# Scan of a Mamba layer: the products with C of four of sixteen states moved from VectorE to ScalarE copies and TensorE products with diagonal tables

### Which function is being tuned?

```python
def step(h, inp):
    ut, dt, bt, ct = inp
    dA = jnp.exp(dt[..., None] * A)
    h = dA * h + (dt * ut)[..., None] * bt[:, :, None, :]
    y = jnp.sum(h * ct[:, :, None, :], axis=-1)
    return (h, y)
...
y = out_y[:, 0] + inv_y[:, 0] + wh_y + invwh_y
```

### What was edited?

For the states 9 to 12 VectorE makes no product. ScalarE copies `states` into the `prod` slot as it is, after the exponential of unit 4n + 3 (VectorE's product came after the recurrence of unit 4n + 1). TensorE multiplies such a slot, block by block, with a diagonal matrix that holds C, in place of a transpose with the identity. The diagonal tables (two images, four states, 512 KB each) lie in DRAM: they are wiped in the stage before the scan, their diagonals are filled in the first tile, and each tile loads four of them into two SBUF buffers. The units at which TensorE adds the products up, and two of the ScalarE units, are shifted.

```diff
+BY_TABLE = (9, 10, 11, 12)
...
     with ExitStack() as ctx:
         a = Stage(nc, ctx, "pin")
...
+        blank = a.sb("blank", [P, BLANK])
...
+            sp.wait_ge(blanked, 1)
+            for i in range(tables.shape[0]):
+                sp.dma_start(tables[i].rearrange("p (r c) -> p r c", c=BLANK),
+                             blank[:].unsqueeze(1).to_broadcast([P, L // BLANK, BLANK])).then_inc(wiped, 16)
...
+            v.memset(blank[:], 0.0).then_inc(blanked, 1)
...
     STEPS_AT = (2, 6, 10, 14)
     RAW_AT = (6, 10, 14, 18)
     DECAY_AT = (8, 16, 24, 28)
-    PLUS_AT = (12, 20, 26, 34)
+    PLUS_AT = (12, 20, 26, 36)
     LOG_AT = (22, 22, 38, 38)
     DELTA_AT = (26, 34, 42, 50)
     ADD_AT = (18, 26, 34, 42)
     SKIP_AT = 50
-    PRODUCTS_AT = {51: (0, 1), 52: (2, 3), 53: (4, 5), 54: (6, 7), 55: (8, 9), 56: (10,), 57: (11,), 58: (12,), 59: (13,),
-                   61: (14,)}
+    PRODUCTS_AT = {50: (0,), 51: (1, 2), 52: (3, 4), 53: (5,), 54: (6, 7), 55: (8,), 56: (9,), 57: (10,), 58: (11,),
+                   60: (12,), 61: (13, 14)}
     EVACUATE_AT = 4
-    A_AT = 54
+    A_AT = 55
     DIAG_AT = 40
...
+        table = a.sb("table", [P, 2, L])
...
+            def fill_diagonal(b, i):
+
+                whole = tables[b * len(BY_TABLE) + i].rearrange("p c -> (p c)")
+                row = xdbl_dram[RK + NS + BY_TABLE[i], b, :]
+                sp.dma_start(bass.AP(whole.tensor, whole.offset, [[L + 1, P], [P, BLOCKS]]),
+                             bass.AP(row.tensor, row.offset, [[1, P], [P, BLOCKS]]),
+                             allow_slow_non_contiguous=True).then_inc(diagonals, 16)
+
+            def load_table(r):
+                b = place(r // len(BY_TABLE))[0]
+                sp.dma_start(table[:, r % 2], tables[b * len(BY_TABLE) + r % len(BY_TABLE)]) \
+                    .then_inc(table_loaded[r % 2], 16)
...
+                    if t == 0 and 4 <= n < 4 + len(BY_TABLE):
+                        for b in range(NB):
+                            fill_diagonal(b, n - 4)
+                    if n == 12:
+                        if t == 0:
+                            sp.wait_ge(diagonals, 16 * NB * len(BY_TABLE))
+                        for i in range(2):
+                            if t or i:
+                                sp.wait_ge(p_done, t * NS + (BY_TABLE[i - 2] - NS + 1 + ADDED + 1))
+                            load_table(t * len(BY_TABLE) + i)
...
+                for i in range(2, len(BY_TABLE)):
+                    sp.wait_ge(p_done, t * NS + (BY_TABLE[i - 2] + 1 + ADDED + 1))
+                    load_table(t * len(BY_TABLE) + i)
...
+            def multiply(n, t):
+                i = BY_TABLE.index(n)
+                pe.wait_ge(table_loaded[i % 2], t * (8 * len(BY_TABLE)) + 16 * (i // 2 + 1))
+                for m in range(BLOCKS):
+                    mm = pe.matmul(ysum[:, m * P:(m + 1) * P], prod[:, n % PR, m * P:(m + 1) * P],
+                                   table[:, i % 2, m * P:(m + 1) * P], start=False, stop=False, skip_group_check=True)
+                mm.then_inc(p_done, 1)
...
                         for m in PRODUCTS_AT.get(i, ()):
-                            add_product(m, False)
+                            if m in BY_TABLE:
+                                multiply(m, t)
+                            else:
+                                add_product(m, False)
...
                         act.activation(dA[i % 2][:], delta[:, s, k], ACT.Exp,
                                        scale=a_par[:, s, k * NS + n:k * NS + n + 1]).then_inc(exp_ready, 1)
+                        if k == 3 and n - 1 in BY_TABLE:
+
+                            act.wait_ge(h_used, t * U + (NK * n + USED))
+                            act.wait_ge(p_done, t * NS + (slot_freed(n - 1) + 2 + ADDED))
+                            act.activation(prod[:, (n - 1) % PR], states[:], ACT.Identity).then_inc(c_done, 1)
...
                             recur(i, k, t * U + i)
-                            if k == 1:
+                            if k == 1 and n - 1 not in BY_TABLE:
```

More of the change, by code:

```diff
@@ L160, in _, with scan_inputs @@
             mm.then_inc(spread, 1)
-def scan_inputs(nc, sems, xn, w_in, w_xproj, taps, xc_dram, z_dram, xdbl_dram):
+def scan_inputs(nc, sems, xn, w_in, w_xproj, taps, xc_dram, z_dram, xdbl_dram, tables):
+    BLANK = 512
     with ExitStack() as ctx:
@@ L181, in scan_inputs @@
         x_stored = [sems(f"pin_x_stored{i}") for i in range(NB)]
-        projected, evacuated, tapped, conv_done, xc_ready, tile_done, zeroed, xd_ready, xd_stored = (
-            sems(f"pin_{n}") for n in ("projected", "evacuated", "tapped", "conv_done", "xc_ready",
-                                       "tile_done", "zeroed", "xd_ready", "xd_stored"))
+        projected, evacuated, tapped, conv_done, xc_ready, tile_done, zeroed, xd_ready, xd_stored, blanked, wiped = (
+            sems(f"pin_{n}") for n in ("projected", "evacuated", "tapped", "conv_done", "xc_ready", "tile_done", "zeroed",
+                                       "xd_ready", "xd_stored", "blanked", "wiped"))
         block = ctx.enter_context(nc.Block())
@@ L223, in _ @@
             sp.wait_ge(xd_stored, 16)
+            sp.wait_ge(wiped, 16 * tables.shape[0])
         @block.tensor
@@ L314, in _, with scan @@
                                                        tapped if t < 8 else conv_done, 1)
-def scan(nc, sems, ident_in, w_dt, params, xc_dram, xdbl_dram, y_dram):
+def scan(nc, sems, ident_in, w_dt, params, xc_dram, xdbl_dram, tables, y_dram):
     U = NK * NS
@@ L351, in scan, with slot_freed @@
     ADDED = NS
+    def slot_freed(n):
+        return n - PR if n >= PR else n - (NS - PR) if n < NS - PR else n - NS
     def turned(ap):
@@ L392, in scan @@
         b_loaded = [sems(f"scan_b_loaded{i}") for i in range(2)]
+        table_loaded = [sems(f"scan_table_loaded{i}") for i in range(2)]
         (wiped, cleared, const_loaded, steps_loaded, c_loaded, c_turned, c_ready, dts_ready, raw, decayed, plus_one, logged,
          summed, delta_ready, dtu_ready, exp_ready, g_ready, scanned, turned_back, h_used, c_done, p_done, d_ready, skipped,
-         a_made, y_evac, y_stored) = (
+         a_made, y_evac, y_stored, diagonals) = (
              sems(f"scan_{n}") for n in ("wiped", "cleared", "const_loaded", "steps_loaded", "c_loaded", "c_turned", "c_ready",
@@ L398, in scan @@
                                          "dtu_ready", "exp_ready", "g_ready", "scanned", "turned_back", "h_used",
-                                         "c_done", "p_done", "d_ready", "skipped", "a_made", "y_evac", "y_stored"))
+                                         "c_done", "p_done", "d_ready", "skipped", "a_made", "y_evac", "y_stored",
+                                         "diagonals"))
         block = ctx.enter_context(nc.Block())
@@ L718, in times_c @@
                                 c.unsqueeze(2).to_broadcast([P, BLOCKS, P]), ALU.mult).then_inc(c_done, 1)
-            def slot_freed(n):
-                return n - PR if n >= PR else n - (NS - PR) if n < NS - PR else n - NS
             v.memset(wdt[:].rearrange("p k d -> p (k d)"), 0.0).then_inc(wiped, 1)
@@ L1903, in build @@
     y_dram = dram("y_dram", [NB * JT + 1, P, L])
+    tables = dram("tables", [NB * len(BY_TABLE), P, L])
     H1, H3 = 12, 8
@@ L1921, in build @@
         group_norm(nc, sems, "gn0", xn, xn, gn_in, gn_out, load=x)
-        scan_inputs(nc, sems, xn, w_in, w_xproj, taps, xc_dram, z_dram, xdbl_dram.rearrange("r b l -> r (b l)"))
-    scan(nc, sems, ident, w_dt, params, xc_dram, xdbl_dram, y_dram)
+        scan_inputs(nc, sems, xn, w_in, w_xproj, taps, xc_dram, z_dram, xdbl_dram.rearrange("r b l -> r (b l)"), tables)
+    scan(nc, sems, ident, w_dt, params, xc_dram, xdbl_dram, tables, y_dram)
     with nc.sbuf_tensor("xr", [P, CT, NB, L], F32) as xr, nc.sbuf_tensor("coef", [P, H1 * NB], F32) as coef, \
```

### Where does the old version spend its time?

The page is one execution under the profiler, slowest core; times in us unless marked ns, Lnnn a source line. Parts: engine busy times, 40 slices in busy tenths (PEclk is TensorE's granted clock), DMA queues, the critical chain, the costliest instruction groups (busy, mean ns, idle before and its releaser), DMA issues. The chain is left out here.

```text
span 7904.6 us, 82613 instructions
## 1 busy us (share of the span) xinstructions
PE 6386.9 (81%) x27562; PEld 3905.4 (49%) x27562; DVE 5696.3 (72%) x4670; ACT 4474.1 (57%) x4663; POOL 4240.3 (54%) x1818
## 2 busy tenths in 40 slices
PE   8996777777777777777777777989788889799998
PEld 3443555555556555555555554344344434345554
DVE  5545999999999999999999995411499489203551
ACT  1116777887777787777777773201388245003550
POOL 0005999999999999999999992200000068000000
PEclk9997898989998888899888998999899989899999
DMA  2111111111111111111111113101311100112112
GB/s 86 62 69 48 56 59 56 62 61 59 56 59 56 59 62 59 57 58 59 56 59 59 61 57 128 64 29 36 45 31 32 41 4 0 48 67 66 48 40 76
DMA packets 192734, 432.91 MB, mean 55 GB/s; under 512 B 70635, under 2 KB 75243, under 8 KB 192188
## 3 DMA queue, kind: packets, MB, share of 16 engines
q1 hardware_dynamic: 192396, 428.64, 16.8%
HBM read 341.15 MB, written 87.43 MB: 54 GB/s over the span
## 5 line engine op out<-in xcount | busy, mean ns | idle before, releaser
L700 POOL TENSOR_TENSOR scan_g<-scan_b_row,scan_dtu 128x1024 f32<-128x1024 f32 x1536 | 3590.1, 2379 | 273.8 <-PE scan_states L475 259.9
L636 ACT ACTIVATE scan_dA<-scan_delta,scan_a_par 128x1024 f32<-128x1024 f32 x1536 | 1711.2, 1118 | 321.4 <-DVE scan_g L711 297.3
L711 DVE TENSOR_TENSOR_SCAN scan_dA<-scan_dA,scan_g 128x1024 f32<-128x1024 f32 x768 | 1755.8, 2286 | 163.8 <-ACT scan_dA L636 162.1
L711 DVE TENSOR_TENSOR_SCAN scan_g<-scan_dA,scan_g 128x1024 f32<-128x1024 f32 x768 | 1744.2, 2271 | 92.0 <-ACT scan_dA L636 92.0
L475 PE MATMUL scan_states<-scan_ident,scan_g 128*128 128x128 f32 x6144 | 988.6, 314 | 948.6 <-DVE scan_prod L717 933.9
L475 PEld LDWEIGHTS scan_states<-scan_ident,scan_g 128*128 128x128 f32 x6144 | 826.4, 163 | 1163.3 <-issue 1123.0
L597 ACT ACTIVATE scan_back<-scan_dA 128x1024 f32<-128x1024 f32 x769 | 786.2, 1022 | 490.9 <-DVE scan_dA L711 479.7
L475 PE MATMUL scan_states<-scan_ident,scan_back 128*128 128x128 f32 x6144 | 918.1, 299 | 127.2 <-ACT scan_back L597 127.1
L475 PEld LDWEIGHTS scan_states<-scan_ident,scan_back 128*128 128x128 f32 x6144 | 805.2, 156 | 366.8 <-ACT scan_back L597 236.9
L690 POOL TENSOR_TENSOR scan_dtu<-scan_delta,scan_xc 128x1024 f32<-128x1024 f32 x96 | 252.3, 2628 | 671.6 <-ACT scan_delta L594 666.9
L1500 DVE TENSOR_REDUCE att_top<-att_ps_s 128x1 f32<-128x1024 f32 x320 | 390.8, 1221 | 245.1 <-PE att_ps_s L1401 211.4
(11 more groups left out here) (196 smaller groups left out, 8331.8 us busy)
## 6 DMA issues: line engine op xcount, KB each, us to landing
scan_b_row<-xdbl_dram SPq DMA_DIRECT2D x384, 512.0 KB, 3.6
scan_xc<-xc_dram SPq DMA_DIRECT2D x25, 512.0 KB, 3.1
y_dram<-scan_yt SPq DMA_DIRECT2D x25, 512.0 KB, 5.5
z_dram<-pin_zt SPq DMA_DIRECT2D x24, 512.0 KB, 2.7
xc_dram<-pin_xc SPq DMA_DIRECT2D x24, 512.0 KB, 4.0
out_y<-y_dram SPq DMA_DIRECT2D x4, 3072.0 KB, 10.6
out_z<-z_dram SPq DMA_DIRECT2D x4, 3072.0 KB, 11.8
proj_o<-o SPq DMA_DIRECT2D x8, 1536.0 KB, 6.6
```

The costliest lines, as they stand in the source:

```text
L636: act.activation(dA[i % 2][:], delta[:, s, k], ACT.Exp, scale=a_par[:, s, k * NS + n:k * NS + n + 1]).then_inc(exp_ready, 1)
L700: pool.tensor_tensor(turned(unit) if k % 2 else plain(unit), plain(b_row[:, n % 2]), plain(dtu[:, k]), ALU.mult).then_inc(g_ready, 1)
L711: v.tensor_tensor_scan(x if k % 2 else y, x, y, 0.0, ALU.mult, ALU.add).then_inc(scanned, 1)
```

### What were the times without the change?

| What | Value |
|---|---|
| Time, median of 3 runs | 7913.14 us (7908.06 to 7916.74) |
| The profiled execution | 7906.38 us, span 7904.6 us |
| TensorE (PE) busy | 6386.9 us, 81% |
| VectorE (DVE) busy | 5696.3 us, 72% |
| ScalarE (ACT) busy | 4474.1 us, 57% |
| GpSimd (POOL) busy | 4240.3 us, 54% |

### What happened to the run time?

New time over old: 1.0064, so slower.

The changed kernel takes 7958.59 us (median of 4 runs, 7953.6 to 7971.41) against 7910.6 us before (4 runs): ratio 1.0064, 95% interval 1.0049 to 1.0078. It is slower by 48 us; the profiled execution has a span of 7960.4 us against 7904.6.

What follows compares the result with a forecast made beforehand. The prediction took VectorE to bound the scan; 5 to 7 us lost for 4.8 saved made about 0.7 us a tile, 17 us, with perhaps 5 us once for the tables: 7933 us, range 7840 to 8000.

Steps and rivals of the forecast that it cites:

- VectorE bounds the scan: In the scan, VectorE's recurrences fill 854 us of 1000 and its products with C another 106; a tile takes about 171 us.
- The saving: In each scan tile, four products of 1.21 us leave VectorE: 4.8 us, all of it on the path.
- waits near units 51, 57 and 61: Second half of a tile: stalls of 2 us near 51, 3 at 57, 1 to 3 at 61, against 1.5 now.
- The sum: Over a scan tile: 5 to 7 us lost for 4.8 us saved, about 0.7 us a tile, 17 us in all.
- 0.6 us of handshake: In each scan tile, VectorE's handshake with ScalarE, no longer hidden behind a product, costs 0.6 us.
- 1.5 us of waits that were there before: Second half of a tile, before the change: VectorE waits for TensorE at the products, 8.7 us in six tiles, 1.5 a tile.
- The likeliest case: Whole kernel: slower, by about 0.7 us a scan tile, 17 us; chance of slower 0.45.
- the other two: Whole kernel: the outcomes faster, chance 0.37, and the same, chance 0.18.
- A table product: TensorE in the scan: one fp32 product in eight blocks, weights loaded for each, 1.9 to 2.6 us against 0.96 by transposes.
- the strongest rival: TensorE in the scan: longer table products with their weight loads, 1.9 to 2.6 us each; no chance of its own given.
- Wiping and filling the tables: Preparing the diagonal tables that hold C adds perhaps 5 us, once.
- The other side: In the scan, TensorE's lag is absorbed, stalls grow by only 2 us a tile, 2.8 remain saved: about 7846 us.

### Why was the prediction right on the direction and low on the size?

A tile is 64 recurrences of VectorE, the units 0 to 63, four for each of the states 0 to 15; means are over the third to the 23rd of the 24 tiles. The last delta sum is the last of the sums from which ScalarE takes the step sizes of the next tile.

The main cause: TensorE is released too late. ScalarE's copy of a state ends some 2 us later than VectorE's product did, and TensorE can't begin the next state before it, in the stretch of a tile where it also makes the last delta sum and the sums of the products. VectorE, relieved of products, comes sooner to the units that need TensorE's results, and gives its gain back by waiting: 3.65 us a tile before unit 51, where ScalarE waits for the last delta sum ahead of the exponential that VectorE needs, and 2.4 us at the product after unit 57. With the copies moved two units earlier and nothing else changed, the kernel took 7889.5 us in place of 7958.6, and was faster than before (7908.2). With VectorE making the same four products one unit later, without copies or tables, the kernel before took 8043.4 us, 135 us more. An estimate from these runs: 135 us lost by the late release, 17 us for the tables behind late copies, less 108 us saved (4.5 us in 24 tiles), make 44 us, of the size of the 48 measured; these costs don't simply add up, as the tables show below. No run released TensorE exactly when VectorE's product had done it, so how the loss divides between the later release and a VectorE that now comes sooner to the same TensorE is not shown.

Point by point:

- *VectorE bounds the scan, and taking four products of 1.21 us from it saves 4.8 us a tile.* Right in kind, a little high: the recurrence after such a product used to start 3.33 us after the one before it, and now starts after 2.20, 1.13 us less; four make 4.5 us.
- *The saving is given back by waits near units 51, 57 and 61.* Right, at all three places. The sizes: 2 us forecast and 3.65 measured before unit 51, 3 and 2.4 after unit 57, 1 to 3 and 1.1 after unit 61. That the three come to 7.1 us against some 7 forecast is luck: the first was too small, and the other two made up for it. The first was sized by TensorE's lateness alone, 2 us. In the mean the last delta sum is taken only 1.2 us later than before, but unit 50 begins 3.6 us sooner, and it is this that makes most of the wait: ScalarE's own wait for that sum went from 0.85 to 3.92 us.
- *The sum: 5 to 7 us lost for 4.8 saved, 0.7 us a tile, 17 us.* The tile grew by 2.3 us, from 171.4 to 173.7, and the kernel by 48 us; the time forecast was 26 us too low. The terms of the sum, taken at their middles (2, 3 and 2 us of waits, 0.6 us of handshake, less 1.5 us of waits that were there before and less 4.8), give 1.3 us a tile and not 0.7. The 1.5 us were some 0.7 too much to take off: of VectorE's waits at products 0.8 us a tile is at the one after unit 33, far from the change, and stays; only 0.8 us (0.5 after unit 49, 0.3 after unit 57) was in the stretch that changed. With the saving 0.3 us too high, that makes the 2.3. Counted by what was measured: waits of 6.8 us more (3.65 before unit 51, 2.1 more than before after unit 57, 1.1 after unit 61) less 4.5 us saved make 2.3. The rest cancels: short new waits for ScalarE's exponentials, the handshake, cost 1.1 us of start time, and the waits at the product after unit 49 and before the next tile's first unit, 0.5 us each, are gone.
- *The direction.* The likeliest case was slower, and it came; but the chance given to it, 0.45, was less than that of the other two together, and the forecast loss of 0.7 us a tile was smaller than the room left in one of its own terms, 1 to 3 us after unit 61.
- *A table product takes 1.9 to 2.6 us.* It takes 1.95 us, the low end. This was the strongest rival, and it is the smaller part: with transposes in its place and no tables loaded, which leaves out the multiplication by C, the kernel still took 7941.6 us, slower than before. That the tables cost 55 us once the copies are early shows that the two costs don't add up: with late copies VectorE waits for TensorE anyway.
- *Wiping and filling the tables costs 5 us once.* Not seen: the first recurrence starts 2.2 us earlier than before, and the first tile takes 172.0 us against 171.1.
- *The other side, 7846 us, if the lag is absorbed.* Nothing absorbed it. With early copies and without the tables, so without that multiplication by C, it was, and the kernel took 7834.1 us, 74 us less than before, of the 108 us that four products of 1.13 us in 24 tiles make.

TensorE's clock falls in this stretch, but that is not what sets the two kernels apart. In the ninth tile after the change its granted clock is at 0.50 of full speed, 1.2 GHz, after the long wait for the copy that ends state 9, and it falls again in state 11 (the view by stretch: PE, PEld, DVE, ACT, POOL busy and counts, PEclk, DMA share, GB/s):

```profile
2190.70:2193.00 2.30, 2.22 (x11) 2.23 (x12) 2.30 (x2) 1.89 (x2) 0.17 (x1) 0.50 0.00 0
2193.00:2201.00 8.00, 5.97 (x35) 4.52 (x35) 7.69 (x4) 6.42 (x7) 8.00 (x4) 0.93 0.00 0
2201.00:2204.30 3.30, 3.30 (x8) 1.50 (x7) 3.15 (x3) 2.94 (x3) 3.30 (x2) 0.58 0.28 96
```

Eight transposes take 1.97 us there and 1.04 us at the full clock, and a sum of four passes 3.11 us in place of 1.88. The kernel before shows the first of these falls too, after a wait of 5.71 us, and in both kernels all of the 21 tiles have it. The second is in 5 of these tiles before and in 7 after, and makes the last delta sum 1.7 us later there; in the mean that is some 0.2 us of the 1.2. Over these tiles the granted clock is 0.902 before and 0.905 after. The Trainium skill, on the page "TensorE: Matmul & The Clock Gate", section "What's actually happening", says that a monitor halves the array's clock when TensorE has been idle; the trace agrees at the first fall, with 0.50 after a wait of 7.73 us. The second has a wait of 1.97 us ahead of it. In the kernel before five tiles fall after a wait of 1.95 us there and one with the same wait does not, so the wait alone does not settle it, and what does isn't shown. With VectorE's products made one unit later the second fall is in 14 of the 21 tiles, so part of the 135 us may be the clock's. With the copies two units earlier TensorE waits 1.3 us ahead of state 10 and the first fall is all but gone (0.99 in the mean), so part of that run's gain may be the clock's too. How much was not measured apart.

### What carries over to other kernels?

Work taken from the bounding engine is worth nothing if the buffer that it used to free is freed later: look at who waits for that release, and put the replacement no later than the work it replaces. An engine that works in order passes a lag on, so look at what stands behind each of its waits. Two costs that hide behind the same wait show their sizes only when one is taken away, so try them singly and together. And before a wait is explained from one tile, look whether the other tiles have it: here the ninth tile showed the last delta sum 2.7 us late, and the mean over 21 tiles is 1.2.

### What did the runs show of the hardware?

- A product with a table, 1024 columns in eight blocks of real fp32 multiplication, takes about twice as long as the same blocks as fp32 transposes (timeline after; the transposes are two products):

```profile
2224.24 1.91 PE L523 MATMUL scan_ysum<-scan_ident,scan_prod 128*128 128x128 f32 x16
...
2233.80 1.95 PE L554 MATMUL scan_ysum<-scan_table,scan_prod 128*128 128x128 f32 x16
```

The Trainium skill, "TensorE: Matmul & The Clock Gate", section "Terms", gives transpose mode as four times faster for FP32; in these blocks, each with its own weight load, 1.95 us against 0.96 (half of 1.91) is a factor of 2.0, and here the measurement decides.

- A ScalarE copy of 128 x 1024 fp32 from PSUM took 1.00 us, against 1.21 us for VectorE's product from the same tile: moving it is cheap in busy time. Its place in the order decided.
- With VectorE making four of the sixteen products of a tile one unit later, TensorE was released some 2.2 us later each time, and the kernel took 135 us more over 24 tiles, 5.6 us a tile, with no work added.
- The clock's second fall, 1.7 us on the last delta sum, is in some tiles of the same kernel and not in others: 5 of 21 before, 7 after, 14 with the products one unit later.
